# The table of positions in two matmuls of 192 columns, one on each half of the array's rows

### Which function is being tuned?

```python
Q, K, V = (heads(q @ W + b) for W, b in ...)           # b, h, s, 16
scores = einsum('bhid,bhjd->bhij', Q, K) / sqrt(16)
rel_idx = clip(pos[None, :] - pos[:, None] + 128, 0, 256)
scores = scores + einsum('bhid,ijd->bhij', Q, rel_table[rel_idx])
ctx = einsum('bhij,bhjd->bhid', softmax(scores), V)
```

### What was edited?

`relative` takes a range of columns. In `step`, the first 192 columns are made where all 384 were, on the half of the rows that the first score product doesn't use. The last 192 columns are made after the second score product, on the other half. The second matmul waits for the first on a new semaphore, `rel_half`, and only the second raises `rel_out`, on which ScalarE waits. The 28 tiles ahead of the steps keep one matmul of 384 columns.

```diff
-        to_take, rel_out = sem("a_to_take"), sem("a_rel_out")
+        to_take, rel_out, rel_half = sem("a_to_take"), sem("a_rel_out"), sem("a_rel_half")
...
-                def relative(T, half_):
+                def relative(T, half_, c0=0, c1=RW):
+
                     g, t = T // ST, T % ST
                     k = g % 2
+                    if c0:
+
+                        pe.wait_ge(rel_half, T - LEAD + 1)
                     if t == 0:
                         pe.wait_ge(m_in[k], 64 * (g // 2 + 1))
                     sem_wait(pe, evac, T)
...
-                    pe.matmul(rb[:, 0:RW], mq[at, k, t * P:(t + 1) * P], rel[at], start=True, stop=True).then_inc(rel_out, 1)
+                    mm = pe.matmul(rb[:, c0:c1], mq[at, k, t * P:(t + 1) * P], rel[at, c0:c1], start=c0 == 0, stop=True, skip_group_check=True)
+                    mm.then_inc(rel_out if c1 == RW else rel_half, 1)
...
                     if more:
-                        relative(T, 1 - h)
+                        relative(T, 1 - h, 0, RW // 2)
                         keys(T, 0)
                     b = scores(n, j, 1)
+                    if more:
+                        relative(T, h, RW // 2, RW)
                     if not has[0] and not has[1]:
                         b.then_inc(scored, 1)
```

### Where does the old version spend its time?

The page is one execution under the profiler, slowest core; times in us unless marked ns, Lnnn a source line. Parts: engine busy times, 40 slices in busy tenths (PEclk is TensorE's granted clock), DMA queues, the critical chain, the costliest instruction groups (busy, mean ns, idle before and its releaser), DMA issues. The chain is left out here.

```text
span 2243.4 us, 42825 instructions
## 1 busy us (share of the span) xinstructions
PE 1944.8 (87%) x14195; PEld 838.5 (37%) x14196; DVE 1588.3 (71%) x2795; ACT 1481.2 (66%) x3059; POOL 1237.2 (55%) x1586
## 2 busy tenths in 40 slices
PE   6868999999999999999999999999946714999990
PEld 3521333333333333333333333333325514777770
DVE  3468899999999999999999999999106631333332
ACT  2211898999899989998999899989833302333330
POOL 2266677777777777777777777777202332000005
PEclk9965899999999999999999999999976557999995
DMA  4476577667767766777677767765427841111107
GB/s 111 150 206 224 146 198 200 184 188 195 197 185 192 196 192 187 197 193 196 188 190 193 199 184 188 204 188 173 124 87 241 269 139 70 37 33 33 37 26 227
DMA packets 341854, 368.41 MB, mean 164 GB/s; under 512 B 35168, under 2 KB 314160, under 8 KB 340912
## 3 DMA queue, kind: packets, MB, share of 16 engines
q1 hardware_dynamic: 326112, 331.56, 53.0%
q0 software_dynamic: 5072, 17.88, 2.6%
q10 hardware_dynamic: 10496, 16.78, 2.4%
HBM read 203.82 MB, written 153.92 MB: 159 GB/s over the span
## 5 line engine op out<-in xcount | busy, mean ns | idle before, releaser
L775 DVE TENSOR_REDUCE a_top<-a_m 128x1 f32<-128x512 f32 x2048 | 1272.6, 681 | 120.5 <-PE a_m L636 109.5
L760 ACT ACTIVATE a_p<-a_sc 128x512 f32<-128x512 f32 x2048 | 1109.4, 604 | 138.6 <-PE a_sc L657 56.6
L636 PE MATMUL a_m<-a_mk,a_mq 48*128 48x512 f16 x2048 | 725.9, 395 | 19.0 <-DVE a_top L775 18.2
L675 PE MATMUL a_o<-a_p,a_v 128*32 128x512 f32 x4096 | 547.2, 606 | 0.7 <-ACT a_p L760 0.7
L657 PE MATMUL a_sc<-a_ql,a_kk 51*128 51x512 f16 (+3 forms) x1280 | 415.1, 351 | 0.8 <-ACT a_p L760 0.5
L563 POOL TENSOR_SCALAR a_over<-a_diff 128x512 f32<-128x512 f32 (+2 forms) x384 | 365.8, 953 | 33.6
L657 PE MATMUL a_sc<-a_qr,a_kk 51*128 51x512 f16 (+3 forms) x1152 | 337.5, 346 | 0.2
L746 ACT ACTIVATE a_stage<-a_r 128x384 f32<-128x384 f32 x512 | 250.8, 490 | 83.7 <-PE a_r L629 64.8
L665 PE MATMUL a_sc<-a_ident,a_band 128*128 128x128 f32 x1472 | 274.4, 293 | 0.0
L636 PEld LDWEIGHTS a_m<-a_mk,a_mq 48*128 48x128 f16 x2048 | 191.6, 94 | 145.1 <-DVE a_top L775 87.8
L657 PEld LDWEIGHTS a_sc<-a_ql,a_kk 51*128 51x128 f16 x1280 | 116.9, 93 | 297.3 <-ACT a_p L760 233.7
(11 more groups left out here) (163 smaller groups left out, 1976.7 us busy)
## 6 DMA issues: line engine op xcount, KB each, us to landing
band_rows<-a_stage SPq DMA_DIRECT2D x128, 764.0 KB, 4.9
a_band<-band_rows SPq DMA_DIRECT2D x128, 512.0 KB, 4.5
a_band<-band_rows SPq DMA_DIRECT2D x128, 256.0 KB, 5.4
c_raw<-in_L_ffn_w ACTq DMA_DIRECT2D x16, 1024.0 KB, 8.9
a_mq<-q_stack SPq DMA_DIRECT2D x64, 192.0 KB, 5.3
a_kk<-k_stack SPq DMA_DIRECT2D x64, 192.0 KB, 3.8
a_v<-v_all SPq DMA_DIRECT2D x32, 256.0 KB, 4.5
a_mk<-k_stack SPq DMA_DIRECT2D x64, 96.0 KB, 5.4
```

The lines of the kernel that those rows point to most:

```text
L636: pe.matmul(ring[(4 * T + x) % 3][:], mq[at, k, t * P:(t + 1) * P], mk[at, k, c0:c0 + 4 * P], start=True, stop=True).then_inc(to_take, 1)
L675: mm = pe.matmul(o[VC * g:VC * g + VC, :], v[:, k, j], pb[:, s % 2, 4 * P * g:4 * P * (g + 1)], start=j == 0, stop=True, skip_group_check= ...
L760: act.activation(pb[:, s % 2, 4 * P * bank:4 * P * (bank + 1)], sc[u % 3][:], ACT.Exp, scale=SOFT).then_inc(exps, 1)
L775: dve.tensor_reduce(top[:, k, t, quarter_:quarter_ + 1], ring[(4 * T + x) % 3][:], AX.X, ALU.max).then_inc(taken, 1)
```

### What were the times without the change?

| | us |
|---|---|
| median of 3 runs | 2244.02 (2242.13 to 2244.21) |
| the profiled execution | 2245.21 |
| its span in the profile | 2243.4 |
| TensorE busy in the span | 1944.8 (87%) |
| VectorE busy | 1588.3 (71%) |
| ScalarE busy | 1481.2 (66%) |
| GpSimd busy | 1237.2 (55%) |
| `relative`, L629, TensorE | 171.8 in 512 matmuls |

### What was expected?

It took TensorE, busy 98.7% of the window, to fill the 2.71 us attention step. Balance gain against the wait, weight load and later table summed to 0 to 0.02 us a step, 484 x 0.007 = +3 us: 2247 us, range 2216 to 2270.

### What happened to the run time?

Slower: a run takes 1.3% more time than it did.

The kernel with the change takes 2271.61 us (median; 2269.13 to 2272.44) against 2243.07 us (2240.74 to 2244.21) for the kernel before on the same chip: ratio 1.013, 95% interval 1.0115 to 1.0145. It is 28.5 us slower, and the measured time lies just above the top of the range (2270).

A forecast was written before the change was run, and what follows sets the result against it.

The forecast's parts named there:

- the wait ends near 0.30 us: Second table matmul's wait: first's 0.08 us streaming, about 0.16 draining, 0.06 to the waiter; ends when second key product could start.
- the second key product stands behind the wait: First stretch of a step, instruction stream: the second key product follows the wait, starting near 0.38 us, ending near 0.60.
- load only then, estimated at 0.06 to 0.10 us: After the wait: weights of the second key product and second table half load only then, costing 0.06 to 0.10 us.
- The gain of up to 0.08 us in a step from the balanced halves: First stretch: 0.60 and 0.44 us become 0.52 us on both halves; at most 39 us over 484 steps.
- the other engines' slack would cut a large effect: Attention tile step: VectorE and ScalarE have about 0.2 us slack, so a large TensorE gain comes through only in part.
- The later table for ScalarE: Table's result reaches ScalarE about 0.35 us later in a step, using up some of ScalarE's slack.

### Why was the prediction wrong?

The prediction named the right place and mis-sized two terms of its sum, the end of the new wait and the load of the weights behind it. The first decided the outcome. Times within a step are counted from the start of the first table matmul. The first stretch of a step goes from there to the next block on all rows, the terms near the diagonal; before the change it took 0.69 us.

- **The failed step: "the wait ends near 0.30 us".** It was put together from the first table matmul's own streaming and draining (0.24 us) and 0.06 us for a semaphore, as if that matmul's end were enough. Ahead of it in the program stands a score product of 512 columns on the other half, which ends at 0.38 us, and the semaphore came only after that: the wait ended at 0.44 to 0.47 us. With the first table matmul issued ahead of that score product, and nothing else moved, the wait ended at 0.30 us and the kernel took 2229.75 us, 0.74% less than before, where the change as made takes 1.3% more. This is the main cause of the outcome: a wait of TensorE for its own matmul, and that matmul behind a longer one.
- **That the second key product stands behind the wait** was right, and it is how the wait costs time. From its weight load to the next block it takes 0.32 us; a wait that ends at 0.44 us gives a first stretch of 0.76 us where it was 0.69, one that ends at 0.30 gives 0.62. With the second table matmul and its wait behind the key product instead, the wait was as late, but it didn't hold the key product, and the kernel took 2241.91 us, 0.2% less than before.
- **That the weights "load only then, estimated at 0.06 to 0.10 us"** had the right event and too high a price: it was 0.02 us. The two errors have opposite signs, so the sum looked better founded than it was. With the load right and the wait still at 0.30 us the forecast would have been a gain, so that it came out on the side of a loss was luck.
- **The gain of up to 0.08 us in a step from the balanced halves** is real but partly lost. With the first table matmul issued first, an ordinary step, one without the work on the guard, fell by 0.065 us (2.713 to 2.648), and a pair of head and batch, 16 steps, by 0.45 us of 44.63.
- **That the other engines' slack would cut a large effect** held for the loss too. Fourteen steps of a pair grew by 1.37 us in all, and the two in which VectorE makes the guard (what the exponential subtracts) gave 0.40 back, since VectorE came to them with more slack. The 0.97 us that are left, in some 30 pairs, are 29 us.
- **The later table for ScalarE** was a small term. With both table matmuls on the one half and no wait, the kernel took 2250.54 us, 4.7 over the kernel before in that comparison; the same with the wait put back took 2302.22 us. So the price of the extra matmul and the later copy is under 5 us, and that of the wait alone, in that form, 52.

The forecast was 2247 us, +3; the measured change was +28.5 us, just past the range.

### What carries over to other kernels?

Where TensorE waits for one of its own matmuls, count the wait from the end of everything that stands ahead of that matmul in the program, also of what runs on the other half of the array, as it came out here; issue the awaited matmul first, before the long ones. What stands behind such a wait in the stream is held with it, so the work that could fill the time belongs in front of the wait; but what then comes later, here the table for ScalarE, can hold another engine. Balancing the two halves of the array paid here even with a wait between them, 0.7% with the wait early, and cost 1.3% with it late: the place of the awaited matmul decided.

### What did the runs show of the hardware?

- **TensorE's semaphores came in the order of the program, across the halves of the array.** The same pair of matmuls, with the same wait, had the wait end 0.20 us after the first one's end when a score product of 512 columns was ahead of it, and 0.06 us after when it wasn't. The increment itself is recorded 0.153 to 0.185 us after the first one's modelled end in the one case and 0.014 us in the other. The Trainium skill, "TensorE: Matmul & The Clock Gate", section "The mechanism" (of part 3), says that matmuls start and end strictly in program order. For the ends these runs agree, as far as a semaphore shows an end (0.06 against 0.20 us).
- **For the starts the trace does not agree.** In the kernel after, the table matmul stands behind both pieces of the first score product in the program, and starts 0.06 us ahead of the second piece, which has to wait for its own half (with the table issued first, a key product started 0.13 us ahead of the second table matmul, which stands before it in the program). The timeline of the kernel after:

```profile
1003.47 0.24 PE L633 MATMUL a_r<-a_rel,a_mq 48*128 48x192 f16 x1
...
1003.47 0.22 PE L662 MATMUL a_sc<-a_qr,a_kk 51*128 51x128 f16 x1
...
1003.53 0.32 PE L662 MATMUL a_sc<-a_ql,a_kk 51*128 51x384 f16 x1
```

- **A semaphore raised just ahead costs a little more.** In the steps in which the score product ahead raises a semaphore too (5, 6, 13 to 15 of a pair), the wait ended 0.227 us after the table's end, against 0.195 to 0.213 us in steps 0 to 4, 7 to 9 and 12. The increment itself came at 0.185 us against 0.153 to 0.162 us: 0.023 us or more. The same page of the Trainium skill, section "The cost: per-tile semaphore tail", gives 26 ns for each increment, as increments go one after the other; the trace agrees with that size.
- **A weight load of 128 columns is recorded at 0.09 us, but cost 0.02 us in the open**, with nothing else to run meanwhile: from the start of the last key product to the next block it takes 0.30 us with its weights loaded ahead, and from the start of the load 0.32 us without.
